# Windowed attention and an LSTM-like scan: another order of TensorE's work in each slot, and another place for its loop's seam

**Profile.** One profiled execution on the slowest core, in us unless ns is written; L12 is line 12 of the kernel. 1 busy time (PEld: TensorE's weight loads), 2 busy tenths in 40 slices (PEclk: granted clock), 3 DMA queues, 4 the chain that ended last, 5 costly groups with the idle time before them and its releaser, 6 DMA issues. The chain is left out here.

```text
span 4670.6 us, 138361 instructions
## 1 busy us (share of the span) xinstructions
PE 4430.0 (95%) x52160; PEld 3414.7 (73%) x52160; DVE 2371.9 (51%) x4046; ACT 2697.3 (58%) x7799; POOL 1810.6 (39%) x1173
## 2 busy tenths in 40 slices
PE   5999999999999999999999999799999999999998
PEld 3666666666666666666666666589999999999997
DVE  1556565665656565656566565523333333333333
ACT  3666666666666666666666666444444444444443
POOL 2444454545455444444454544411122222222222
PEclk8999999999999999999999999999999999999999
DMA  4445444545454454544454544520120220220200
GB/s 128 116 127 123 127 125 124 126 126 130 120 130 125 126 126 126 125 124 125 125 128 124 130 119 122 132 114 0 72 94 13 108 108 0 108 108 0 108 36 36
DMA packets 737431, 486.09 MB, mean 104 GB/s; under 512 B 548858, under 2 KB 683002, under 8 KB 733308
## 3 DMA queue, kind: packets, MB, share of 16 engines
q1 hardware_dynamic: 737020, 479.59, 36.7%
HBM read 310.92 MB, written 168.57 MB: 103 GB/s over the span
## 5 line engine op out<-in xcount | busy, mean ns | idle before, releaser
L1159 POOL TENSOR_TENSOR arena<-arena 128x784 f32<-128x784 f32 x512 | 765.3, 1495 | 1351.5 <-DVE arena L951 1350.5
L813 ACT ACTIVATE arena<-ps,arena 128x196 f32<-128x196 f32 x2048 | 840.4, 422 | 446.4 <-DVE arena L945 446.4
L870 ACT ACTIVATE arena<-ps,gate_bias 128x128 f32<-128x128 f32 x1824 | 569.9, 363 | 849.2 <-PE ps L726 849.2
L726 PEld LDWEIGHTS ps<-arena 128*128 128x128 f32 x7296 | 862.3, 192 | 18.1 <-DVE arena L1060 1.8
L726 PE MATMUL ps<-arena 128*128 128x128 f32 x7296 | 863.8, 275 | 1.9 <-DVE arena L1060 1.6
L717 PE MATMUL ps<-arena 128*128 128x256 f32 x3648 | 839.7, 380 | 11.7 <-issue 11.7
L485 PE MATMUL ps<-arena 128*128 128x512 f32 x1536 | 773.9, 627 | 3.7 <-DVE arena L919 2.8
L717 PEld LDWEIGHTS ps<-arena 128*128 128x128 f32 x3648 | 671.4, 191 | 91.1 <-issue 12.0
L556 PEld LDWEIGHTS ps<-arena 128*98 128x98 f32 x4096 | 462.6, 129 | 183.7 <-issue 168.0
L803 ACT ACTIVATE arena<-arena 32x512 f32<-32x512 f32 x512 | 577.7, 1128 | 9.6
L1052 DVE TENSOR_TENSOR arena<-arena 128x256 f32<-128x256 f32 x304 | 129.3, 425 | 837.4 <-ACT arena L870 837.4
(11 more groups left out here) (58 smaller groups left out, 4303.2 us busy)
## 6 DMA issues: line engine op xcount, KB each, us to landing
arena<-v_scratch SPq DMA_DIRECT2D x1024, 98.0 KB
arena<-in_x SPq DMA_DIRECT2D x128, 512.0 KB, 4.3
arena<-k_scratch SPq DMA_DIRECT2D x256, 225.5 KB, 3.8
arena<-tn_scratch SPq DMA_DIRECT2D x9, 4096.0 KB, 21.4
k_scratch<-arena SPq DMA_DIRECT2D x64, 512.0 KB, 3.8
v_scratch<-arena SPq DMA_DIRECT2D x64, 512.0 KB, 4.5
t_scratch<-arena SPq DMA_DIRECT2D x256, 128.0 KB, 4.2
tn_scratch<-arena SPq DMA_DIRECT2D x256, 128.0 KB, 3.3
```

Of the source, the lines that this page charges most:

```text
L726: last = mm(ps[:, 3 * (r // 2 % 2) + k, lo:lo + COLS], w_h[:, k, kt, P * m:P * m + P], prev[:, kt, :], start=False, stop=(m == G - 1 and k ...
L813: last = copy(probs[u % BUFS][:, s, :], ps[:, S_BANK + s // 2, 256 * (s % 2):256 * (s % 2) + KEYS], ACT.Exp, bias=nmx[u % BUFS][:, s:s + 1 ...
L870: last = nc.scalar.activation(gate[k][:, COLS * m:COLS * m + COLS], ps[:, 3 * (r // 2 % 2) + k, COLS * (G * (r % 2) + m):COLS * (G * (r % ...
L1159: nc.gpsimd.tensor_tensor(probs[u % BUFS], probs[u % BUFS], rc[u % BUFS].unsqueeze(2).to_broadcast([P, HPG, KEYS]), ALU.mult)\
```

**Timings so far.**

- time, median of 3 runs: 4669.51 us (4665.8 to 4677.31)
- profiled execution: 4672.46 us, span 4670.6 us
- busy, share of the span: PE 95%, ACT 58%, DVE 51%, POOL 39%
- from 120 to 2920 us (attention): PE busy 2669.8 of 2800 us, ACT 1858.85, DVE 1681.65, POOL 1371.74, granted clock 0.98
- from 3040 to 4670 us (scan): PE busy 1604.87 of 1630 us
- one slot with relative products only, 1592.59 to 1597.03 us, start to start: scores 0.82, relative products 2.02, value product 0.58, transposes 1.02 us

**Task.**

```python
x = x + attention(ln_over_channels(x))     # 8 heads of 32, blocks of 8x8 queries,
                                            # windows of 14x14 keys (halo 3), relative
                                            # position terms, out projection and bias
t = tokens(x)                               # (8, 4096, 256)
t = t + scan(ln_over_channels(t))           # i, f, g, o gates of x@U + h@V over 4096 steps
#   c_new = h * c + i * g ;  h = o * tanh(c_new)
```

```python
attn = softmax(q @ k.T * SCALE + rel_height + rel_width, masked)   # 64 x 196
out  = attn @ v                                                    # 64 x 32
```

**Modification.** In every slot TensorE now runs the transposes of unit u-2, then the other products, then the scores of unit u, then the value product of unit u-2. Before it ran the scores of unit u, some of the other products, the value product of unit u-3, the rest of them, and the transposes of unit u-2. The other products are dealt to the slots anew: relative products in slots 0 and 4 (before 4 and 6), a mean in slot 1 and one in slot 3 (before 0 and 1), both query products in slot 6 (before 3), the two variances and the first output product in slot 5, one spread in slot 7, the other one in slot 0 of the next row. Both key products now use one PSUM bank. The bodies of TensorE's loop begin between the query products of slot 6 and the scores of unit 6; those of the other engines begin at slot 0 as before. ScalarE, VectorE and GpSimd follow: VectorE inverts the sums of unit u-1 in slot u ahead of the maxima of unit u, GpSimd divides unit u-1 there. The same instructions run in all, and the ends of the attention (the last rows, written out) are put in the matching order.

```diff
@@ -489,14 +489,17 @@
 
                 if m == 0:
                     pe.wait_ge(xn_ready, count(n, 1, 1))
-                    await_(pe, r_evac, count(n, HEADS, -HEADS))
+                    await_(pe, t_ready, count(n, 2, -6))
                 else:
-                    await_(pe, t_ready, count(n, 2, -6))
-                project((MISC_A, MISC_B)[m], w_k, m, lambda kt: xn[:, kt, :]).then_inc(k_ready, 1)
+                    pe.wait_ge(k_evac, count(n, 2, 1))
+                project(MISC_B, w_k, m, lambda kt: xn[:, kt, :]).then_inc(k_ready, 1)
 
             def values(n, i):
 
-                pe.wait_ge(k_evac, count(n, 2, i + 1))
+                if i == 0:
+                    await_(pe, r_evac, count(n, HEADS, -(HEADS // 2)))
+                else:
+                    pe.wait_ge(k_evac, count(n, 2, 2))
                 for s in range(2):
                     t = 2 * i + s
                     for kt in range(G):
@@ -506,14 +509,20 @@
 
             def queries(n, m):
                 pe.wait_ge(v_evac, count(n, 2, m + 1))
+                if m == 0:
+                    await_(pe, r_evac, count(n, HEADS))
+                else:
+                    await_(pe, t_ready, count(n, 2, -5))
                 project((MISC_A, MISC_B)[m], w_q, m, lambda kt: xn[:, kt, :]).then_inc(q_ready, 1)
 
             def relate(n, odd, ahead=True):
 
                 if odd == 0:
-                    await_(pe, q_evac, count(n, 2, 3 if ahead else 2), 2 * ROWS)
+                    pe.wait_ge(q_evac, count(n, 2, 2))
                 else:
                     pe.wait_ge(r_evac, count(n, HEADS, HEADS // 2))
+                    if ahead:
+                        await_(pe, v_evac, count(n, 2, 3), 2 * ROWS)
                 qv = q_b[n[1] % 2].rearrange("p g (o r c x) -> p g o r c x", o=2, r=BLK, c=BLK)
                 rv = ps[:, MISC_A, :].rearrange("p (g r c x) -> p g r c x", g=G, r=BLK, c=BLK)
                 halves = (slice(0, P // 2), slice(P // 2, P))
@@ -581,89 +590,92 @@
 
                 if m == 0:
                     pe.wait_ge(o_evac, count(n, DUOS, DUOS))
-                    await_(pe, q_evac, count(n, 2, 8), 2 * ROWS)
+                    await_(pe, v_evac, count(n, 2, 8), 2 * ROWS)
                 else:
                     pe.wait_ge(t_ready, count(n, 2, 1))
+                    await_(pe, q_evac, count(n, 2, 8), 2 * ROWS)
                 project(MISC_B, w_o, m, lambda kt: o_b[n[1] % 2][:, kt, :].rearrange("p (x r c) -> p r x c", x=NB, r=BLK))\
                     .then_inc(y_ready, 1)
 
-            def step(n):
...
+            def turn_next(n, u):
+                if u >= 2:
+                    turn_probs(n, u - 2)
+                elif exists(row(n, -1)):
+                    turn_probs(row(n, -1), u + UNITS - 2)
+
+            def weigh_next(n, u):
+                if u >= 2:
+                    weigh_values(n, u - 2)
+                elif exists(row(n, -1)):
+                    weigh_values(row(n, -1), u + UNITS - 2)
+
+            def first_part(n):
+
+                before, past, late = row(n, -1), row(n, -2), row(n, -3)
+                after, ahead, far = row(n, 1), row(n, 2), row(n, 3)
+                turn_next(n, 0)
+                if exists(late):
+                    spread2(late)
+                if exists(after):
+                    relate(after, 0)
                 scores(n, 0)
+                weigh_next(n, 0)
+
+                turn_next(n, 1)
                 if exists(far):
                     mean1(far)
...
                 if exists(ahead):
                     keys(ahead, 0)
...
                 scores(n, 1)
+                weigh_next(n, 1)
+
+                turn_next(n, 2)
+                if exists(ahead):
+                    keys(ahead, 1)
+                    values(ahead, 0)
+                scores(n, 2)
+                weigh_next(n, 2)
+
+                turn_next(n, 3)
                 if exists(past):
                     mean2(past)
...
                 if exists(ahead):
                     values(ahead, 1)
...
                 scores(n, 3)
...
+                weigh_next(n, 3)
+
+                turn_next(n, 4)
+                if exists(after):
+                    relate(after, 1)
                 scores(n, 4)
...
+                weigh_next(n, 4)
+
+                turn_next(n, 5)
                 if exists(far):
                     var1(far)
                 if exists(past):
                     var2(past)
...
+                if exists(before):
+                    output(before, 0)
                 scores(n, 5)
+                weigh_next(n, 5)
+
+                turn_next(n, 6)
+                if exists(ahead):
+                    queries(ahead, 0)
+                    queries(ahead, 1)
+            def last_part(n):
+                before, far = row(n, -1), row(n, 3)
+                scores(n, 6)
+                weigh_next(n, 6)
+
+                turn_next(n, 7)
                 if exists(far):
                     spread1(far)
...
                 if exists(before):
                     output(before, 1)
...
+                scores(n, 7)
+                weigh_next(n, 7)
 
             def normalise(n):
                 mean1(n)
@@ -677,6 +689,21 @@
                     values(n, i)
                 for m in range(G):
                     queries(n, m)
+
+            def chain_rows():
+
+                for n in range(4):
+                    first_part((0, n))
+                    last_part((0, n))
+                first_part((0, 4))
+                with pe.Fori(2, ROWS // 2 - 2) as half:
+                    for n in range(2):
+                        last_part((half, n))
+                        first_part((half, n + 1))
+                for n in range(3):
+                    last_part((ROWS // 2 - 2, n))
+                    first_part((ROWS // 2 - 2, n + 1))
+                last_part((ROWS // 2 - 2, 3))
 
             pe.wait_ge(proj_consts, 16 * 5)
             normalise((0, 0))
...
@@ -773,7 +800,7 @@
             def keep_keys(n, m):
                 await_(act, k_stored, count(n, 16))
                 act.wait_ge(k_ready, count(n, 2, m + 1))
-                copy(k_st[:, m, :], ps[:, (MISC_A, MISC_B)[m], :], ACT.Copy, scale=SCALE).then_inc(k_evac, 1)
+                copy(k_st[:, m, :], ps[:, MISC_B, :], ACT.Copy, scale=SCALE).then_inc(k_evac, 1)
 
             def keep_values(n, i):
                 await_(act, v_stored, count(n, 16))
@@ -822,21 +849,25 @@
             def step(n):
                 before, after, ahead = row(n, -1), row(n, 1), row(n, 2)
                 for u in range(UNITS):
-                    if u >= 3:
-                        keep_turned(n, u - 3)
+                    if u >= 2:
+                        keep_turned(n, u - 2)
                     elif exists(before):
-                        keep_turned(before, u + UNITS - 3)
+                        keep_turned(before, u + UNITS - 2)
+                    if exists(ahead):
+                        if u == 2:
+                            keep_keys(ahead, 1)
+                        if u == 6:
+                            keep_queries(ahead, 0)
                     if exists(after):
                         place_queries(after, u)
+                    if exists(ahead):
+                        if u == 1:
+                            keep_keys(ahead, 0)
+                        if u in (2, 3):
+                            keep_values(ahead, u - 2)
+                        if u == 6:
+                            keep_queries(ahead, 1)
                     weigh(n, u)
-                    if u in (0, 1) and exists(ahead):
-                        keep_keys(ahead, u)
-                    if u == 2 and exists(ahead):
-                        keep_values(ahead, 0)
-                        keep_values(ahead, 1)
-                    if u == 3 and exists(ahead):
-                        keep_queries(ahead, 0)
-                        keep_queries(ahead, 1)
 
             def project_row(n):
                 for m in range(G):
...
@@ -969,44 +1000,51 @@
                 stt(sums, ps[:, MISC_B, :], bo[:, m:m + 1], sums, ALU.add, ALU.add).then_inc(t_ready, 1)
 
             def step(n):
...
+                before, past, late, after, far = row(n, -1), row(n, -2), row(n, -3), row(n, 1), row(n, 3)
                 for u in range(UNITS):
...
                     if u == 0:
                         if exists(past):
                             residual(past, 1)
                         if exists(before):
                             keep_result(before, 2)
+                    if u == 1 and exists(after):
+                        place_relative(after, 0, range(0, 1))
+                    if u == 2 and exists(before):
+                        keep_result(before, 3)
+                    if u in (4, 6):
+                        keep_result(n, (u - 4) // 2)
+                    if u == 5 and exists(after):
+                        place_relative(after, 1, range(1, 2))
```

(133 more changed lines are left out.)

1 line of the change is left out of this document (removed).

**After the run.** Faster: a run takes 4.7% less time than it did.

| | before | after |
|---|---|---|
| time, median of 4 runs each | 4670.8 us | 4449.41 us (4445.66 to 4458.02) |
| ratio | | 0.9528 (95% interval 0.9509 to 0.9547) |
| profiled execution: span, mean granted clock | 4670.6 us, 0.981 | 4449.4 us, 0.990 |
| one row of the attention (200 to 2600 us) | 45.93 us | 42.37 us |

The account below looks back on a forecast made before the run. The prediction took TensorE to bound the attention, busy 2669.8 of 2800 us. Waits of 1.9 us a row won, less 0.2 of new ones, gave 1.7 us for 62 rows, 105 us: 4565 us, range 4520 to 4630.

Parts of the forecast that it names:

- What can be won is TensorE's idle time.: Attention: TensorE bounds it and no instruction is added or removed, so only its waits, 62 us in 1,500 us, can go.
- The waits for GpSimd ahead of the mean and the spread: Mean's sum made in slot 6, used in slot 1; spread further from its inversion: 1.1 us a row should go.
- The jump of TensorE's loop: Seam wait ahead of scores, 1.55 us there: behind four long query products it may be hidden, 0.8 us a row.
- The price in slack: Transposes follow their scores by one slot and a value product, formerly two slots: 0.2 us a row of new waits allowed.
- The feared other outcome: In-order VectorE and GpSimd queues make the chain late, 0.35 us in each of eight slots: 4725 us; slower had 0.10.

**Why the kernel became 221 us faster, and why that was forecast at half.**

The forecast was 105 us, to 4565 us (4520 to 4630); measured were 221 us, to 4449.41 us.

**The main cause.** The largest part, about 89 us, is that TensorE's products themselves take less time because of their neighbours. In the order before, most slots put other products on both sides of the value product and so moved four times between full-array products and small-tile ones; now the transposes and the other full-array products stand together, and so do the scores and the value product. A change between the two forms costs about 0.1 us. All products of a row took 43.96 us before and 41.66 now; 1.43 of these 2.3 us are neighbours, each group counted at its median at full clock. Two runs bear this out. Moving one product in each of seven slots of the new order back behind the scores made the kernel 122 us slower (4571.28 us), and of the 1.97 us a row about 1.1 were the changes of form, the rest mostly new waits. Putting the value product of the old order straight behind the scores took about 1.1 us a row off the products in this way, and the kernel gained only 20 us (4648.44 us), as the value products then waited 3 us a row for VectorE's copy of their transposes. That the next weights aren't loaded ahead across such a change was read from the trace (TensorE's weight loads begin together with the group's matmuls); it was not isolated from other effects of the change of form.

**"What can be won is TensorE's idle time."** This is the step that failed, and it cost the forecast its size: it took a busy TensorE for one whose work is fixed. Busy time fell by 135.8 us with the same 52160 matmuls. The trace before already had a sign of it: a mean's matmul, between small tiles on both sides, took 652 ns and one of a projection, as wide, 621.

**The waits for GpSimd ahead of the mean and the spread** were forecast to go, 1.1 us a row. They went: 1.17 us a row, 73 us. With GpSimd's sum alone moved earlier, the kernel before took 61 us less (4607.11 us), so the wait ahead of the mean was a true one. A third wait stood in the kernel before, for VectorE's copy ahead of one value product a row, 0.23 us each and too short to be listed; it went as well, 14 us.

**The jump of TensorE's loop** was forecast to be hidden behind the query products, for 0.8 us a row. It wasn't, and this is the second step that failed: 0.77 us a row were open before, 0.69 after. The place of the jump matters all the same. In the kernel before, an output product and transposes stood ahead of it, 12 matmuls that last 2.8 us. With the new order and the jump at slot 0, as it was before, the 32 matmuls of a value product stand ahead of it and last 0.6 us; the jump left 4.41 us open in each body, the clock fell to 0.50 behind it, and the kernel took 4602.93 us. So of the whole gain only 65 us are there without the move of the jump, and the move saves what the order would otherwise have lost, 154 us. With the jump just ahead of the query products it was 4545.02 us. What remained open came from VectorE: the second query product waits for a residual (VectorE's sum of an output product and the input) that ended at 1557.76 us, and the scores behind the jump began at 1562.41, 4.65 us later; with the residual made ahead of a maximum the kernel took 4417.57 us. An estimate from these traces is that a jump costs about 4.7 us from its issue (4.67 us stood open in the gap shown at slot 0), and that only work already handed over hides it. The Trainium skill's page Runtime: NRT & Kernel Launch, section Instruction fetch mechanics, says that a taken branch whose target isn't in the fetched window must first fetch it by DMA. The traces agree as far as they go: a 16 KB packet of the instruction queue starts 2.6 to 3.1 us ahead of the scores at every jump looked at in after, but no trace tells which engine it is for. The Trainium skill's page TensorE: Matmul & The Clock Gate, section Architectural detail, gives TensorE's queue 64 entries; that a value product, 32 matmuls with 32 loads, would then fill the queue is an estimate from that page, in line with the gap at slot 0.

**The granted clock** was left out of the forecast. Before, a window of 1.6 us (1541.0 to 1542.6) was run at 0.50 with TensorE busy throughout, and the eight transposes and sixteen scores around it took 1.42 and 1.59 us for 1.04 and 0.89. After, such stretches are rare (mean 1.00 for 0.98 from 120 us to the end of the attention). They added 0.77 us a row before and 0.09 after, 42 us in all. Why the clock fell there is open, and no run isolates it.

**The price in slack**, 0.2 us a row of new waits allowed, was nearly nothing: in after the only wait listed from 1000 to 2500 us is the one at the jump. The chain of maxima, exponentials, inversion and division fits between a unit's scores and its transposes. The feared other outcome, that this chain comes 0.35 us late in each slot, did not come.

The sum by term, for 62 rows: neighbours 89, GpSimd's waits 73, clock 42, the wait for the copy 14, the open part of the jump 5, together 223 us; the rest of the products' time takes 2 back, which gives the 221. The split between neighbours and clock rests on medians of the traces, not on a run of its own.

**What to carry to other kernels.**

A busy TensorE isn't a full one: compare the same group with different neighbours, start to start, and put groups of one array form side by side, as long as their inputs still arrive in time; the regrouping of the old order alone won 20 us where 125 or more were expected. Look for the hidden waits in such times, too: if a group starts at a fixed distance behind another engine's end, as the value product 0.24 us behind VectorE's copy, it waited, whether a wait is listed or not. The seam of a loop, the place where its body ends and it jumps back, belongs behind few and long instructions whose waits are over early; look at what the last wait ahead of it is for. And a wait that names a releaser which the instruction doesn't need is a hint at such a seam.

**What was not expected of the hardware.**

The gap at a jump (4.4 us on average where little work stood ahead of it) is followed by products at half clock: the granted clock was 0.50 from 1069.5 to 1071.2 us and 0.65 to 1073, and that alone cost the kernel with the jump at slot 0 about 1.1 us a row beyond the gap (low clock added 1.24 us a row to its products, against 0.09 in after). The gap of 1.8 us in after had no such stretch behind it: the clock was 1.00 from 1562.4 to 1566.0 us. But a gap isn't needed for it: in before it was 0.50 from 1541.0 to 1542.6 us, with TensorE busy throughout.
